# Shifting the batches of a pair against each other, and feeding the first two weight chunks together, in a two-layer gated attention kernel

## The diff under test

- Chunks 0 and 1 both come in halves (`first.0` to `first.3`), loaded among the eight pieces of the transposed context. TensorE takes the units of both chunks in turn: `project.0-1`, `8-9`, `2`, `10`, `3`, `11`, `4-7`, then two products of ones, then `12` on. The products of ones ahead of the work go from 12 to 16.
- The first LayerNorm's turn of batch 0 stands after unit 21 and not after unit 14. The two batches of a pair follow each other in the same sublayer; the second sublayer of the second pair moves behind the third of the first pair (`turn2.2` from behind unit 61 to behind unit 139).
- The PSUM banks `double0` and `double1` belong to the even and the odd batches throughout, so the waits between batches for banks change; the feed-forward part of batches 0 to 3 uses `single`, `kg`, `double0`, `double1`.
- The row maxima of the gate and the up codes are found by two instructions of 1024 elements instead of one of 2048.

The core of the diff (the lists of VectorE, ScalarE and GpSimd follow the same order):

```diff
     "tensor": """
-project.0-14 turn1.0 project.15 scores0.0 turn1.1 project.16 turn_probs0.0 project.17-18 pv0.0 scores0.1 project.19-21
-turn_probs0.1 project.22-26 turn2.0 project.27 low.0 project.28-30 turn_low.0 project.31-32 lora.0 pv0.1 project.33
...
-gate.3 up.3 turn_inter.1 down.1 turn_inter.2 down.2 turn_inter.3 down.3
+project.0-1 project.8-9 project.2 project.10 project.3 project.11 project.4-7 warm.0-1 project.12-21 turn1.0
+project.22-23 scores0.0 project.24 turn1.1 project.25-28 turn_probs0.0 scores0.1 project.29-35 turn_probs0.1
+project.36 pv0.0-1 project.37-47 turn2.0-1 low.0-1 project.48-53 turn_low.0 project.54 turn_low.1 project.55-56 lora.0
+project.57-67 lora.1 project.68-70 turn1.2 project.71-87 turn1.3 project.88-93 scores0.2 project.94-95 scores0.3
+turn_probs0.2 project.96-101 turn_probs0.3 project.102-107 pv0.2 project.108-111 pv0.3 project.112 turn3.0
+project.113-118 turn3.1 project.119-130 scores1.0-1 turn_probs1.0 project.131-135 pv1.0 project.136 turn_probs1.1
+project.137-139 turn2.2 project.140 pv1.1 project.141-150 low.2 turn2.3 project.151-159 low.3 project.160-170
+turn_low.2-3 project.171-175 lora.2 project.176-181 lora.3 project.182-187 turn_g.0 project.188-190 turn3.2
+project.191 gate.0 scores1.2 turn3.3 turn_probs1.2 turn_u.0 pv1.2 scores1.3 up.0 turn_probs1.3 turn_u.1 pv1.3 turn_g.1
+turn_inter.0 down.0 gate.1 turn_g.2 gate.2 turn_u.2 up.1-2 turn_g.3 turn_u.3 gate.3 up.3 turn_inter.1 down.1
+turn_inter.2 down.2 turn_inter.3 down.3
...
     "sync": """
-ctxT.0 first.0 w.1 first.1 ctxT.1-7 small.0 x.0 bias.0 x.1 w.2 ctx.0-1 x.2 w.3 x.3 w.4 up.0 down.0 ii.0 ctx.2 w.5
...
+first.0 ctxT.0-1 first.2 ctxT.2-5 first.1 ctxT.6-7 first.3 bias.0 w.2 x.0 small.0 w.3 x.1 ctx.0 x.2 ctx.1 w.4 up.0 w.5
...
-        att_bank = [double[0], double[0], double[0], kg]
...
+        att_bank = [double[b % 2] for b in range(NB)]
...
+        ffn_bank = [[single[h][:, :] for h in range(NH)], [kg[:, h, :] for h in range(NH)],
+                    [double[0][:, h, :] for h in range(NH)], [double[1][:, h, :] for h in range(NH)]]
...
+            def load_first(n):
+                i, h = divmod(n, NH)
+                sp.dma_start(w_raw[:, i, h * HALF:(h + 1) * HALF], w_chunks[i].rearrange("p (h k) m -> h p (k m)", h=NH)[h]).then_inc(first_loaded[n], 16)
...
+            def upper_first(n):
+                i, h = divmod(n, NH)
+                act.wait_ge(first_loaded[n], 16)
+                nc.scalar.activation(w_hi[:, i, 4 * h:4 * h + 4, :].rearrange("p k m -> p (k m)"), w_raw[:, i, h * HALF:(h + 1) * HALF],
+                                     ACT.Copy).then_inc(first_hi[n], 1)
...
-            for _ in range(WARM):
-
-                nc.tensor.matmul(double[1][:, 1, 0:P], ones[:, :], ones[:, :], start=True, stop=True)
+            def warm(count):
+                for _ in range(count):
+                    nc.tensor.matmul(single[1][:, 0:P], ones[:, :], ones[:, :], start=True, stop=True)
+
+            warm(WARM)
...
-                if i == 0 and k % 4 == 0:
-                    pe.wait_ge(w0_hi, k // 4 + 1)
+                if i <= 1 and k % 4 == 0:
+                    pe.wait_ge(first_hi[NH * i + k // 4], 1)
...
             def turn2(b):
                 pe.wait_ge(xn2_ready.sem, xn2_ready.at(b))
+                if b >= 2:
+
+                    pe.wait_ge(x3_done.sem, x3_done.at(b - 2))
...
             def turn3(b):
                 pe.wait_ge(xn3_ready.sem, xn3_ready.at(b))
+                if b < 2:
+
+                    pe.wait_ge(x1_done.sem, x1_done.at(b + 2))
...
+            def find_scale_u(b):
                 v.wait_ge(xs_u_done.sem, xs_u_done.at(b))
+                code_scale(codes_u[b], amax_u[b], scale_u[b], rscale_u[b], rs_u)
...
```

More of the change, by code:

```diff
@@ L37 @@
+project.137-139 turn2.2 project.140 pv1.1 project.141-150 low.2 turn2.3 project.151-159 low.3 project.160-170
[3 more added lines that the diff above has]
+turn_inter.2 down.2 turn_inter.3 down.3
 """,
     "vector": """
-ctxT.0 weights.1 ctxT.1-7 stats1.0-1 norm1.0 small.0 norm1.1 weights.2 project.7 scores0.0 project.15 turn_probs0.0
@@ L40 @@
[L40 to L48, removed]
+first.0 ctxT.0-1 first.2 ctxT.2-5 first.1 ctxT.6-7 first.3 bias.0 project.7 weights.2 stats1.0 norm1.0 stats1.1
+weights.3 project.15 norm1.1 scores0.0 stats1.2 small.0 project.23 weights.4 turn_probs0.0 scores0.1 stats1.3
@@ new lines @@
+weights.5 turn_probs0.1 project.31 pv0.0 split_up.0 pv0.1 norm2.0 weights.6 norm2.1 project.39 low.0 project.47 low.1
+route.0-1 weights.7 turn_low.0 norm1.2-3 turn_low.1 lora.0 weights.8 project.55 weights.9 project.63 lora.1
+weights.10-11 norm3.0 scores0.2 norm3.1 weights.12-13 scores0.3 turn_probs0.2-3 pv0.2 weights.14 pv0.3 weights.15-16
+scores1.0 norm2.2 turn_probs1.0 weights.17 scores1.1 norm2.3 pv1.0 turn_probs1.1 weights.18 pv1.1 weights.19 codes.0
+scale_u.0 scale_g.0 low.2 weights.20 route.2 halve.0 low.3 weights.21 route.3 turn_low.2-3 weights.22-23 lora.2
@@ L49 @@
+scale_g.1 lora.3 norm3.2 codes.1 norm3.3 scale_u.1 halve.1 scores1.2 gate.0 turn_probs1.2 pv1.2 scores1.3 silu.0
+turn_probs1.3 scale_i.0 pv1.3 codes.2 scale_g.2 down.0 scale_u.2 codes.3 gate.1 scale_u.3 gate.2 scale_g.3 silu.1-2
+scale_i.1 gate.3 scale_i.2 silu.3 down.1 scale_i.3 down.2-3
 """,
     "scalar": """
-ctxT.0 weights.1 ctxT.1-7 small.0 project.7 weights.2 turn1.0 project.15 ctx.0-1 scores0.0 turn_probs0.0 turn1.1
-weights.3 mean2.0 scores0.1 turn_probs0.1 split_up.0 project.23 weights.4 turn2.0 ctx.2 low.0 ctx.3 turn_low.0
@@ L53 @@
[L53 to L61, removed]
+first.0 ctxT.0-1 first.2 ctxT.2-5 first.1 ctxT.6-7 first.3 project.7 weights.2 project.15 weights.3 turn1.0 small.0
@@ new lines @@
+ctx.0 project.23 scores0.0 weights.4 turn1.1 ctx.1 split_up.0 turn_probs0.0 scores0.1 weights.5 turn_probs0.1
+project.31 mean2.0-1 weights.6 project.39 turn2.0 project.47 turn2.1 low.0 weights.7 low.1 ctx.2-3 turn_low.0
+project.55 weights.8 turn_low.1 mean3.0 weights.9 project.63 turn1.2 weights.10 project.71 mean3.1 weights.11
+project.79 turn1.3 project.87 weights.12 project.95 scores0.2 weights.13 turn_probs0.2 scores0.3 project.103
+turn_probs0.3 weights.14 project.111 mean2.2 turn3.0 weights.15 project.119 weights.16 mean2.3 project.127 weights.17
@@ new lines @@
+turn3.1 scores1.0 turn_probs1.0 scores1.1 turn_probs1.1 weights.18 mean4.0 project.135 turn2.2 project.143 weights.19
+norm4.0 mean4.1 turn2.3 project.151 weights.20-21 low.2 scale_u.0 project.159 norm4.1 low.3 project.167 weights.22
+turn_low.2-3 weights.23 project.175 scale_g.0 mean3.2 project.183 mean3.3 turn_g.0 project.191 turn3.2 scale_g.1
+scale_u.1 scores1.2 turn_probs1.2 turn3.3 gate.0 turn_u.0 mean4.2 scores1.3 turn_probs1.3 norm4.2 turn_u.1 scale_i.0
+turn_inter.0 mean4.3 turn_g.1 scale_g.2 norm4.3 turn_g.2 scale_u.2 gate.1 turn_u.2 gate.2 scale_u.3 scale_g.3 turn_g.3
@@ L64 @@
     "gpsimd": """
-var1.0-1 ctx.0-1 var1.2 var2.0 var1.3 ctx.2 var3.0 var2.1 var3.1 ctx.3 var2.2 load_ffn.0 var2.3 load_ffn.2 var3.2-3
-load_ffn.1 var4.0 codes.0 var4.1 codes.1 gate.0 var4.2 silu.0 codes.2 var4.3 gate.1 codes.3 down.0 gate.2 silu.1-2
-gate.3 silu.3 down.1-2
+var1.0-2 ctx.0-1 var2.0 var1.3 var2.1 ctx.2 load_ffn.0 var3.0 ctx.3 load_ffn.2 var3.1 load_ffn.1 var2.2-3 var4.0
+codes.0 var4.1 codes.1 var3.2-3 gate.0 var4.2 silu.0 codes.2 var4.3 down.0 codes.3 gate.1-2 silu.1-2 gate.3 silu.3
+down.1-2
 """,
     "sync": """
-ctxT.0 first.0 w.1 first.1 ctxT.1-7 small.0 x.0 bias.0 x.1 w.2 ctx.0-1 x.2 w.3 x.3 w.4 up.0 down.0 ii.0 ctx.2 w.5
-ctx.3 w.6-9 row.0-1 w.10 row.2-3 w.11 row.4 w.12-23 store.0-7
+first.0 ctxT.0-1 first.2 ctxT.2-5 first.1 ctxT.6-7 first.3 bias.0 w.2 x.0 small.0 w.3 x.1 ctx.0 x.2 ctx.1 w.4 up.0 w.5
+x.3 w.6 ctx.2 down.0 w.7-8 ii.0 w.9 ctx.3 w.10-14 row.0 w.15 row.1 w.16-20 row.2 w.21-22 row.3-4 w.23 store.0-7
 """}
@@ L79 @@
 SHARED = 0
-WARM = 12
+WARM = 16
 SWIGLU_LIMIT = 10.0
@@ L205, in flamingo_gated_two_layers @@
         neg_maxr, sumr, invr = (col(n) for n in range(8, 11))
-        _, _, amax_i, scale_g, scale_u, scale_i, rscale_g, rscale_u, rscale_i = (col(n) for n in range(11, 20))
+        amax_g, amax_u, amax_i, scale_g, scale_u, scale_i, rscale_g, rscale_u, rscale_i = (col(n) for n in range(11, 20))
         wgT = ctx_raw[:, :, :].rearrange("p n d -> p (n d)").bitcast(BF16).rearrange("p (k i) -> p k i", k=KD)
@@ L224, in flamingo_gated_two_layers @@
         qiT = [t.rearrange("p (k t) -> p k t", k=KI) for t in qiT_flat]
-        codes_gu = [t[:, 0:2 * D].rearrange("p (n d) -> p n d", n=2) for t in ffn]
         codes_bits_g, codes_bits_u, inter_bits = ([t.bitcast(BF16)[:, 0::2] for t in ts] for ts in (codes_g, codes_u, xs_i))
@@ L248, in flamingo_gated_two_layers @@
         w_hi_done, w_lo_done, chunk_done = event("w_hi_done"), event("w_lo_done"), event("chunk_done")
-        w0_loaded = [sem(f"w0_half{h}_loaded") for h in range(NH)]
-        w0_hi, w0_lo = sem("w0_hi"), sem("w0_lo")
```

(102 more changed lines are left out.)

34 lines of the change are left out of this document (4 added, 30 removed).

## The computation

```python
# x, ctx: (32, 128, 1024) f32
x = x + tanh(g_xattn[0]) * attention(layernorm(x), ctx)                 # keys = values = ctx
x = x + tanh(g_ffn[0]) * routed_lora(layernorm(x), A, B, Wr, br)        # 8 heads of rank 16, softmax router
# third sublayer: projected attention; the values are ctx itself
Q = layernorm(x) @ Wq.T + bq;  K = ctx @ Wk.T + bk                      # Wq, Wk: 1024 x 1024
x = x + tanh(g_xattn[1]) * softmax(Q @ K.T / 32) @ ctx
# fourth sublayer: quantised SwiGLU (row scales from max |.|, codes in -127..127)
x = x + tanh(g_ffn[1]) * quant_ffn(layernorm(x), w_gate, w_up, w_down, scales, smoothing)
```

## The kernel as it stood

| | before |
|---|---|
| median of 3 runs | 199.44 us (198.38 to 199.88) |
| profiled execution | 199.65 us, span of its slowest core 197.8 us |
| TensorE matmul (PE) busy | 178.2 us, 90% of the span |
| TensorE weight load (PEld) | 149.3 us, 75% |
| VectorE (DVE) | 127.1 us, 64% |
| ScalarE (ACT) | 110.8 us, 56% |
| GpSimd (POOL) | 56.5 us, 29% |
| DMA | 27.76 MB, mean 140 GB/s |

### Its profile

One profiled execution on the slowest core, in us unless ns is written; L12 is line 12 of the kernel. 1 busy time (PEld: TensorE's weight loads), 2 busy tenths in 40 slices (PEclk: granted clock), 3 DMA queues, 4 the chain that ended last, 5 costly groups with the idle time before them and its releaser, 6 DMA issues.

```text
span 197.8 us, 3019 instructions; the slowest of 8 cores (196.3 to 197.8 us)
## 1 busy us (share of the span) xinstructions
PE 178.2 (90%) x1156; PEld 149.3 (75%) x1156; DVE 127.1 (64%) x223; ACT 110.8 (56%) x193; POOL 56.5 (29%) x65
## 2 busy tenths in 40 slices
PE   7489799999999999999998999999999976787870
PEld 7258598897898888899987999999999753343330
DVE  0485599785865536378085535475677469799864
ACT  3561385855752283334267436674577887767530
POOL 2001137231200070010007003026050238858490
PEclk9958999999999999999999999999999999999998
DMA  6969998980302009999962997599000000020025
GB/s 123 319 229 258 306 339 234 286 294 13 109 19 89 0 3 235 223 203 169 248 205 99 124 220 247 85 179 298 23 2 2 3 0 0 2 106 3 0 106 212
DMA packets 12446, 27.76 MB, mean 140 GB/s; under 512 B 1680, under 2 KB 4752, under 8 KB 12432
## 3 DMA queue, kind: packets, MB, share of 16 engines
q1 hardware_dynamic: 9824, 24.43, 40.2%
q0 software_dynamic: 2608, 3.15, 12.4%
HBM read 28.62 MB, written 2.10 MB: 155 GB/s over the span
## 4 chain that ended last, share of the span: by engine, by line
PE 63%; DVE 11%; DMA 11%; ACT 6%; SPq 4%; issue 2%; POOL 1%; DVEq 0%; POOLq 0%; ACTq 0%
PE kg L646 11%; PE kg L652 11%; PE kg L649 10%; DMA xs<-in_x_dram 6%; DMA w_raw<-in_w_chunks_dram 5%; PE double L658 4%; PE single L678 4%; PE double L794 4%; PE double L752 3%; PE single L711 3%; PE double L820 2%; SPq L333 2%; DVE w_parts L842 2%; PE single L658 2%; PE double L690 1%
## 5 line engine op out<-in xcount | busy, mean ns | idle before, releaser
L842 DVE TENSOR_TENSOR w_parts<-w_raw,w_parts 128x1024 fp32r<-128x1024 f32 x23 | 28.1, 1223 | 19.8 <-ACT w_parts L486 19.8
L646 PE MATMUL kg<-kT_parts,w_parts 128*128 128x256 f32 x128 | 37.4, 292 | 0.2 <-DVE w_parts L842 0.2
L652 PE MATMUL kg<-kT_parts,w_parts 128*128 128x256 f32 x128 | 36.2, 283 | 0.0
L649 PE MATMUL kg<-kT_parts,w_parts 128*128 128x256 f32 x128 | 36.2, 283 | 0.0
L486 ACT ACTIVATE w_parts<-w_raw 128x1024 fp32r<-128x1024 f32 x23 | 24.3, 1058 | 20.9 <-PE kg L652 10.4
L646 PE MATMUL kg<-ctxT_parts,w_parts 128*128 128x512 f32 x64 | 27.4, 429 | 2.9 <-ACT ctxT_parts L467 2.9
L649 PE MATMUL kg<-ctxT_parts,w_parts 128*128 128x512 f32 x64 | 26.1, 407 | 0.8 <-DVE ctxT_parts L853 0.8
L652 PE MATMUL kg<-ctxT_parts,w_parts 128*128 128x512 f32 x64 | 25.8, 403 | 0.0
L646 PEld LDWEIGHTS kg<-kT_parts,w_parts 128*128 128x128 f32 x128 | 24.4, 191 | 1.2 <-DVE w_parts L842 0.9
L396 POOL TENSOR_SCALAR var_eps<-sq_sum 128x1 f32<-128x1 f32 x12 | 3.0, 251 | 75.9 <-ACT deviations L548 75.8
L649 PEld LDWEIGHTS kg<-kT_parts,w_parts 128*128 128x128 f32 x128 | 24.5, 191 | 0.2
(11 more groups left out here) (195 smaller groups left out, 361.7 us busy)
## 6 DMA issues: line engine op xcount, KB each, us to landing
w_raw<-in_w_chunks_dram SPq DMA_DIRECT2D x23, 512.0 KB, 8.0
ctxT_raw<-in_ctx_T_dram SPq DMA_DIRECT2D x8, 256.0 KB, 7.2
xs<-in_x_dram SPq DMA_DIRECT2D x4, 512.0 KB, 13.3
ctx_raw<-in_ctx_dram SPq DMA_DIRECT2D x4, 512.0 KB, 12.6
out_dram<-xs SPq DMA_DIRECT2D x8, 256.0 KB, 2.1
wuT<-in_w_up_T_dram POOLq DMA_DIRECT2D x1, 1024.0 KB, 18.1
wdT<-in_w_down_T_dram POOLq DMA_DIRECT2D x1, 1024.0 KB, 15.6
ctx_raw<-in_w_gate_T_dram POOLq DMA_DIRECT2D x1, 1024.0 KB, 15.8
```

Of the source, the lines that this page charges most:

```text
L646: nc.tensor.matmul(bank, w_hi[:, i % 2, k, :], of_hi, start=(k == 0), stop=False)
L649: nc.tensor.matmul(bank, w_hi[:, i % 2, k, :], of_lo, start=False, stop=False)
L652: ins = nc.tensor.matmul(bank, w_lo[:, i % 2, k, :], of_hi, start=False, stop=(k == KD - 1))
L842: nc.vector.tensor_tensor(w_lo[:, i % 2, :, :].rearrange("p k m -> p (k m)"), w_raw[:, i % RAW, :], w_hi[:, i % 2, :, :].rearrange("p k m ...
```

## Timing with the edit

The kernel now needs 2.0% more time.

The changed kernel takes 203.48 us (median; 203.33 to 204.24) against 199.28 us: ratio 1.0199, 95% interval 1.0158 to 1.0239. It is 2% slower, where 193 us were forecast. Times are medians of all executions of a kernel; each ratio leaves out the few in which cores were slowed at a lower granted clock, so it can differ a little from the quotient of the medians.

The account below looks back on a forecast made before the run. The prediction took TensorE to bound the kernel in its long middle, so time could come only from the two ends: 199.4 us less 5 at the start and 1.5 in the tail gives 193 us, range 188.5 to 197.5.

Parts of the forecast that it names:

- the full middle of the kernel passes on to the end what the start gains: Middle, TensorE busy all 30 us from 110 to 140 us: work kept, so the start's credited 5 us reaches the end.
- a few microseconds come from the start: Start, first two chunks: each early piece feeds two units, sixteen units end near 19.5 us, not 25.4; 5 us credited.
- the first turn, behind unit 21, would find its LayerNorm ready: Start: the turn, which waited 1.48 us for LayerNorm before, should find it ready behind unit 21.
- the tail gives 1.5 us: Tail, VectorE tight: more code scales before the last projection and last attention sums ahead of codes give about 1.5 us.
- The way to a slower time that was named: Projection's end: second pair's second sublayer leaves TensorE waiting twice some 4 us, head gains nothing: about 204 us; slower by over 1% 0.06.

## Looking back

### Why the prediction was wrong

The main cause of the slowdown is a DMA collision between 80 and 110 us. The change issued the three 1 MB feed-forward loads within 9 us (72.0, 77.1 and 80.6 us, before 83.6, 105.7 and 122.7), and moved two 512 KB rows of smoothing factors from 73 us to 90 us, in among the weight chunks. The chunks that TensorE was about to need then landed late, one after 15.99 us. On the slowest core TensorE stood for 3.46 us and ran at half clock for some 6 us after. With the three loads alone put apart again, the changed kernel took 196.21 us, 2% under the kernel before; with the two rows alone moved later, 197.38 us. The old kernel with both groups put in these places took 208.5 us, 4.3% over its own time, and with the loads alone stacked only 200.64 us.

- **That the full middle of the kernel passes on to the end what the start gains** was the step that failed. TensorE's busy share in the old middle showed that its operands came in time under the old order of the loads, not that they would under another. The prediction read the middle from TensorE and VectorE, and did not cost the new lists of GpSimd and SyncE, though the DMA share there stood at 0.85 already. What that left out was given no time in the sum. The stretch from the first to the last product with a low weight part of chunks 8 to 23 took 76.3 to 82.7 us by core, and 74.9 us on all with the loads apart.
- **That a few microseconds come from the start** was right in kind. The forecast had the sixteen units of the first two chunks done near 19.5 us in place of 25.4 (without the LayerNorm's turn among them), and credited 5 us. They were done between 20.2 and 22.5 us by core. On the slowest core 24 of their products had begun by 15 us, where it had been 12, and the clock was full from 10 to 15 us, where it had been half. The sum had no term for the products of ones in the middle of the start: they are four (two steps of two) and take 1.05 us. Feeding two units with each early piece is worth 3.2 us: 199.42 us with the units of the two chunks one after the other, 196.21 us with them in turn. With the loads apart the last unit's last product began at 147.0 us on the slowest core, 149.6 before: 2.6 us of the 5 credited reached the end of the projection, so the term was too large even without the collision. That the first turn, behind unit 21, would find its LayerNorm ready held: the slowest core shows no wait there. The gain also varied: chunk 8 began 3.0 us later on core 1 than on core 4, where the last half of chunk 1 had landed at 14.97 us and not at 17.23.
- **That the tail gives 1.5 us** was too much. The forecast took it from earlier code scales and attention sums on VectorE, the tight engine there. From the last unit's last product to the end of the slowest core it took 48.2 us before (149.6 to 197.8) and 47.5 us after (154.0 to 201.5): 0.7 us. VectorE is still busy for 4.93 us of 5 from 170 to 175 us, as it was for 4.90 from 165 to 170 us before. So with the loads apart the whole change gave 3.5 us by the medians (199.75 to 196.21) and 4.1 by the ratio of 0.9795, where 6.5 were forecast.
- **The way to a slower time that was named**, the second pair's second sublayer holding up the end of the projection, did not happen: after the last unit nothing was lost, and no wait of over 1.1 us stands on the slowest core after 120 us. That the 204 us named for it lie near the measured 203.48 us is chance. What made the kernel slower was not among the ways considered.
- **The metric is the slowest core.** In the profiled run core 4 ended at 192.5 us, 5.3 us earlier than before, and core 1 at 201.5 us. A wait that strikes some cores in each run, and not always the same, sets the time as surely as one that strikes all.

The number of bytes alone is not the cause. With the two rows moved later, behind the chunk that had come late, the DMA moved as much from 80 to 110 us (7.11 MB on the slowest core, against 6.88) and TensorE did not wait for a weight part. What counted was that the rows stood ahead of the chunk in its own queue while the loads took over half of the engines' time: the chunk asked for behind both rows landed 16.0 us later on the slowest core, and 8.3 us later once the rows were out of its way.

Open: why that chunk took 12.5 us on core 4, which did not wait for it, and 16.0 us on core 1, with the same list of steps; and what the stacked loads alone cost the old kernel, 0.5%. The rows alone were not moved in the old kernel; in the changed one, with the rows among the chunks and the loads apart, no core waited for a weight part.

### What to carry to other kernels

When a change reorders a kernel whose main engine is full, list every DMA by its issue time before and after, those on other engines' lists too, and ask of each stretch what the stream that feeds the main engine now shares it with. Loads that need not come until later can be spread over a longer time: moving three of them was worth 7.3 us between two kernels that do the same work (203.48 and 196.21 us, each beside the old kernel's 199.28 and 199.75). Look at all cores: where the same list of steps gains 5 us on one and loses 4 on another, something outside that list, here the arrival of data, sets the time of some.

### What the runs showed of the hardware

The bytes of the feed-forward loads cost the DMA engines about twice what those of the chunks did. From 80 to 110 us of core 1 after the change (packets, MB, share of 16 engines):

```profile
q0 software_dynamic: 1818, 2.35, 55.4%
q1 hardware_dynamic: 1235, 4.50, 45.1%
```

That is 23.6% of the engines' time for each MB of the feed-forward weights (55.4 / 2.35) and 10.0% for each MB of chunks and rows (45.1 / 4.50). In the old kernel with both groups moved it was 25.1% and 13.8%. The packets hold 1.3 KB and 3.6 KB, and one took 0.15 us and 0.18 us of an engine (the share of 16 times 30 us, divided by the number of packets), so the time went by packets more than by bytes. Whether their size is the reason is not shown, as the two queues also differ in the engine that issues them.

The chunks' queue got less than half of the engines' time here, and 44.3% with the rows moved later, where nothing stalled: the share was the same, and what stood in that queue ahead of the chunk was not. The Trainium skill, "DMA: Bandwidth & Descriptors", section "Queues, rings and completion order", says that each engine takes turns between the queues it has work for, a packet at a time. With packets that take 0.15 and 0.18 us that gives each queue about half of the time, and 55.4% and 45.1% are near it; the 1818 and 1235 packets are not the equal numbers that turns would give if both queues always had work, and no run here separates it from other ways of sharing.

A wait of 3.46 us was followed by the lower of TensorE's two clock levels (granted 0.50 from 112 to 114 us, 1.2 of 2.4 GHz): nine products of 256 columns came 0.21 us apart where they had been 0.12 us, and the sixteen matmul instructions of `scores1` for one batch took 3.41 us of the chain, where the same sixteen for the next took 1.79. By these alone the lower clock cost 2.4 us (9 times 0.09, plus 1.62), on top of the wait.
